# A three-part decoder layer on one core: two hardware loops written out as straight code, with waits on constants

**Trace summary.** The page is one execution under the profiler, slowest core; times in us unless marked ns, Lnnn a source line. Parts: engine busy times, 40 slices in busy tenths (PEclk is TensorE's granted clock), DMA queues, the critical chain, the costliest instruction groups (busy, mean ns, idle before and its releaser), DMA issues. The chain is left out here.

```text
span 1353.0 us, 20711 instructions
## 1 busy us (share of the span) xinstructions
PE 1285.0 (95%) x7036; PEld 668.9 (49%) x7036; DVE 814.5 (60%) x1981; ACT 573.6 (42%) x1408; POOL 521.3 (39%) x528
## 2 busy tenths in 40 slices
PE   4779999999999999999999999999997998989996
PEld 1335445545545544554554554455543554545553
DVE  4657428535644852743663474284576887877875
ACT  3544314224422431432442343144386665656662
POOL 0314503421430350342243044034215776767764
PEclk9989999999999999999999999999998999999999
DMA  8430110011011011001101101102210121111111
GB/s 292 151 121 1 32 62 1 8 24 63 1 32 63 1 32 64 1 16 42 37 1 32 62 1 32 62 1 80 80 36 1 48 63 48 47 51 59 47 40 40
DMA packets 62576, 63.52 MB, mean 47 GB/s; under 512 B 42512, under 2 KB 43280, under 8 KB 60560
## 3 DMA queue, kind: packets, MB, share of 16 engines
q1 hardware_dynamic: 62480, 62.32, 14.8%
HBM read 36.09 MB, written 16.78 MB: 39 GB/s over the span
## 5 line engine op out<-in xcount | busy, mean ns | idle before, releaser
L70 PE MATMUL bank<-xT,in_w 128*128 128x512 f16 x512 | 195.0, 381 | 16.4 <-DVE in_w L471 16.3
L71 PE MATMUL bank<-xT,in_w 128*128 128x512 f16 x512 | 194.8, 381 | 0.0
L72 PE MATMUL bank<-xT,in_w 128*128 128x512 f16 x512 | 194.8, 380 | 0.0
L1071 POOL TENSOR_TENSOR hsum<-hh 128x512 f32<-128x512 f32 x8 | 10.2, 1274 | 319.1 <-DVE hh L949 319.1
L1071 POOL TENSOR_TENSOR hsum<-hsum,hh 128x512 f32<-128x512 f32 x48 | 61.1, 1273 | 174.3 <-DVE hh L949 174.3
L821 ACT ACTIVATE work<-bank 128x512 f16<-128x512 f32 x64 | 37.3, 583 | 173.4 <-PE bank L72 173.4
L953 DVE SCALAR_TENSOR_TENSOR hT<-hh,hT 128x512 f16<-128x512 f32 x64 | 74.3, 1160 | 44.5 <-ACT hT L843 44.5
L843 ACT ACTIVATE hT<-hh 128x512 f16<-128x512 f32 x64 | 40.3, 630 | 139.3 <-DVE hh L949 139.3
L70 PE MATMUL bank<-hT,conv_fc_w 128*128 128x512 f16 x256 | 97.0, 379 | 0.0
L71 PE MATMUL bank<-hT,conv_fc_w 128*128 128x512 f16 x256 | 97.0, 379 | 0.0
L72 PE MATMUL bank<-hT,conv_fc_w 128*128 128x512 f16 x256 | 97.0, 379 | 0.0
(11 more groups left out here) (253 smaller groups left out, 3269.5 us busy)
## 6 DMA issues: line engine op xcount, KB each, us to landing
xs<-in_x_dram SPq DMA_DIRECT2D x8, 1024.0 KB, 5.2
x_scratch<-xs SPq DMA_DIRECT2D x8, 1024.0 KB, 4.0
out_dram<-xs SPq DMA_DIRECT2D x32, 256.0 KB, 2.0
xs<-x_scratch SPq DMA_DIRECT2D x24, 256.0 KB, 3.0
stage<-in_in_wT_dram SPq DMA_DIRECT2D x3, 1024.0 KB, 13.3
stage<-in_fc_wT_dram SPq DMA_DIRECT2D x2, 1024.0 KB, 9.4
raw<-in_out_wT_dram SPq DMA_DIRECT2D x2, 1024.0 KB, 13.7
raw<-in_cproj_w_dram SPq DMA_DIRECT2D x1, 2048.0 KB, 18.4
```

Source lines behind the costliest of these rows:

```text
L70: pe.matmul(out, l_hi, r_hi, start=start and n == 0, stop=False)
L71: pe.matmul(out, l_hi, r_lo, start=False, stop=False)
L72: mm = pe.matmul(out, l_lo, r_hi, start=False, stop=stop and n == last)
L1071: pool.tensor_tensor(hsum[:, :], first_h, hh[:, g % 2, :], ALU.add)\
```

**Timings so far.**

- time, median of 3 runs: 1353.49 us (1353.1 to 1353.72)
- profiled execution: its own time, its span: 1354.81 us, 1353.0 us
- mean granted TensorE clock: 0.985
- instructions in the profile: 20711
- TensorE (PE) busy: 1285.0 us, 95%
- VectorE (DVE) busy: 814.5 us, 60%
- ScalarE (ACT) busy: 573.6 us, 42%
- GpSimd (POOL) busy: 521.3 us, 39%
- instruction queues (q8, q14): 96 packets, 1.21 MB

**Computes.**

```python
x = x + _L0_attn_ref(_layernorm(x), ...)    # in_proj, conv over 4 taps, SiLU gate, norm, fc, cproj, out
x = x + _L0_xattn_ref(_layernorm(x), ctx_1024, mask, ...)
x = x + _L0_ffn_ref(_layernorm(x), Wg, We, be)
...
p = hidden_states @ in_proj_w.T
h, gate = (p[..., :I], p[..., I:])
gate = silu(gate)
conv = conv_general_dilated(hc, conv_w, ..., feature_group_count=G) + conv_b[None, :, None]
h = transpose(conv, (0, 2, 1)) * gate
hn = _layernorm(h, ln_g, ln_b)
m = silu(hn @ fc_w.T + fc_b) @ cproj_w.T + cproj_b
return (m + h) @ out_w.T
...
probs = softmax(where(attention_mask, q @ k * scale, -1e30))
return (probs @ v) @ Wo + bo
...
probs = softmax(h @ Wg); best = argmax(probs)
locations = cumsum(one_hot(best), axis=0) - 1.0      # a token past its expert's capacity is dropped
out = gate * kept * (h @ We + be)
```

**Modification.** The seven `Fori` loops (five engines of the first stage, and `steps`, which serves the five engines of the last stage) become Python loops, which the program writes out when it is built. The same work is issued in the same order. `b` and the step numbers are now plain integers everywhere, so every wait is on a constant, addresses are constants, and the tests for `isinstance(b, int)` fall away. The hunks left out are those of the other engines of the first stage, with the same edit.

```diff
--- before.py
+++ after.py
@@ -751,7 +751,7 @@
             pe.wait_ge(p_vec, 1)
             for half in range(HALVES):
                 tile(0, half)
-            with pe.Fori(1, B - 1) as b:
+            for b in range(1, B - 1):
                 for half in range(HALVES):
                     tile(b, half)
             for half in range(HALVES):
...
@@ -1187,7 +1187,7 @@
             for k in range(BSUBS):
                 body(0, k, lambda d: k - d)
             loaded(eng)
-            with eng.Fori(1, B) as b:
+            for b in range(1, B):
                 for k in range(BSUBS):
                     body(b, k, lambda d: b * BSUBS + (k - d))
             for k in range(STEPS_TAIL):
@@ -1204,7 +1204,7 @@
                 if real(y):
                     sp.wait_ge(yb_done, y + 1)
                     sp.dma_start(out_v[(b - 1) * BSUBS + k], xr[:, k, :]).then_inc(out_stored[k], 16)
-                if not isinstance(b, int):
+                if 0 < b < B:
                     sp.wait_ge(out_stored[k], 16 * b)
                     sp.dma_start(xr[:, k, :], x1_dram[b * HALVES + k // SUBS, :, k % SUBS, :])\
                       .then_inc(x1_landed[k], 16)
@@ -1225,12 +1225,12 @@
                         for c in range(chunks)]
 
             def batch_of(w, b):
-                return w[:, b] if isinstance(b, int) else w[:, bass.ds(b, 1)].rearrange("p b t k n -> p (b t) k n")
+                return w[:, b]
 
             def step(b, k, j):
                 p, t, s, w, y = j(PV_AT), j(T2_AT), j(S_AT), j(WE_AT), j(Y_AT)
                 if real(p):
-                    if isinstance(b, int) and p == 0:
+                    if p == 0:
                         pe.wait_ge(p_evac, ALL_JOBS)
                     pe.wait_ge(pr_done, p + 1)
                     at_least(pe, pt_lo, p)
...
@@ -1429,7 +1429,7 @@
                 if fresh(l):
                     slot = (k - LN2_AT) % RING
                     lb = b if k >= LN2_AT else b - 1
-                    if isinstance(lb, int) and lb == 0:
+                    if lb == 0:
                         dve.wait_ge(x_landed[1], 16 * (B + 1))
                     else:
                         at_least(dve, x1_landed[slot], 16 * lb)
@@ -1496,9 +1496,9 @@
                     dve.wait_ge(ri_done, s + 1)
                     at_least(dve, pr_done, s - 1)
 
-                    dve.tensor_scalar(rw[:, (k - S_AT) % 2, :], ri[:, :], attends[:, bass.ds(s, 1)], None,
+                    dve.tensor_scalar(rw[:, (k - S_AT) % 2, :], ri[:, :], attends[:, s:s + 1], None,
                                       ALU.mult).then_inc(rw_done, 1)
...
```

More of the change, by code:

```diff
@@ L615, in a_sp @@
                 tile(0, half, x_v[1, half])
-            with sp.Fori(1, B - 1) as b:
+            for b in range(1, B - 1):
                 for half in range(HALVES):
@@ L860, in a_act @@
                 tile(0, half)
-            with act.Fori(1, B - 1) as b:
+            for b in range(1, B - 1):
                 for half in range(HALVES):
@@ L1032, in a_dve @@
                 tile(0, half)
-            with dve.Fori(1, B - 1) as b:
+            for b in range(1, B - 1):
                 for half in range(HALVES):
@@ L1096, in a_pool @@
                 tile(0, half)
-            with pool.Fori(1, B - 1) as b:
+            for b in range(1, B - 1):
                 for half in range(HALVES):
@@ L1243, in step @@
                     sb_ = b if k >= S_AT else b - 1
-                    if isinstance(b, int) and s == 0:
+                    if s == 0:
                         pe.wait_ge(p_evac, VW_JOB + 9)
@@ L1273, in step @@
                     x3 = x3T[:, (k - WE_AT) % 2]
-                    if isinstance(b, int) and w == 0:
+                    if w == 0:
                         pe.wait_ge(c_lo, 2)
@@ L1332, in step @@
                     normalise(p, k % 2, xr[:, (k - PV_AT) % RING, :], xn3, rs3, nb3, nb3_done, t3_tr, xn3_done)
-                if isinstance(b, int) and s == 2:
+                if s == 2:
                     split_weights()
```

**Outcome.** Change in run time: -0.61%.

| | before | after |
|---|---|---|
| time, median of 4 runs | 1353.61 us | 1345.44 us (1344.46 to 1346.58) |
| span of the profiled execution | 1353.0 us | 1344.5 us |
| instructions in the profile | 20711 | 20032 |

The ratio is 0.9939, with a 95% interval of 0.9921 to 0.9956: the kernel became 8.2 us faster, with 6.0 to 10.7 us as the bounds by the interval.

What follows compares the result with a forecast made beforehand. The prediction took TensorE to bound the first stage and a ring through VectorE, GpSimd and ScalarE the last. Its terms summed as 1353.5 - 9.5 - 0.5 = 1343.5 us, between 1339.5 and 1347.5 us.

Steps and rivals of the forecast that it cites:

- the ring: Last stage: a ring through VectorE, GpSimd and ScalarE sets the period of a step, 9.71 us within a turn.
- The size of the jump: Last stage's loop: three disturbed periods exceed 9.71 us by 4.75 us for one jump; two jumps cost 9.5 us.
- its one jump: First stage's loop, where TensorE sets the pace: removing the jump back was put at 0.5 us, an estimate.
- the arithmetic on registers: Last stage's steps: nothing counted for its removal; a tenth of a microsecond a step would give 2.4 us more.
- The rival: Last stage: fetching straight code pauses VectorE 1.2 us in each of 16 steps, giving 1362.7 us; chance of slower 0.04.
- The sum: Whole kernel: 1353.5 us less 9.5 us for last-stage jumps and 0.5 us for the first stage, 1343.5 us.

**Why the prediction was right, and where it was only nearly so.**

**The main cause.** The kernel became 8.2 us faster because VectorE's program of the last stage no longer jumps back. Before, its loop of three turns jumped twice, and at each jump VectorE stood still, first for 3.0 us and then, a few instructions later, for 1.1 to 1.3 us, with nothing that it waited for. With VectorE alone written out in that stage, and every other loop kept, the kernel took 1344.5 us, against 1345.44 us for the whole change and 1353.7 us before. The last stage works in steps of 9.71 us, and the time of 25 steps, the loop's 24 and one more, fell from 252.91 to 243.66 us in that run, and to 243.46 us with the whole change.

**The path.** The prediction said that a ring through VectorE, GpSimd and ScalarE sets the period of a step, beside a TensorE that was busy for 95.45 of 100 us. That VectorE's pauses reach the end of the kernel held. That the ring sets the 9.71 us is not shown, and the trace of before speaks for TensorE: within a turn it was busy for 59.19 of 60 us, and most of what it lacked in the longer stretch it lost at a jump (26.39 of 30 us from 1120 to 1150 us). No run made TensorE's own work shorter, so what sets the undisturbed period stays open. TensorE, ScalarE and GpSimd jump as well, but neither ScalarE, GpSimd nor TensorE's matmuls show a wait for issue in the last stage, and with VectorE straight their loops leave a difference of 0.2 us.

**The size of the jump.** It was predicted as 4.75 us, as the excess of the three disturbed periods behind the first jump over 9.71 us, and 9.5 us for two. The second jump has 11.75, 11.68 and 10.13 us, an excess of 4.43 us, so the two make 9.18 us; the 25 steps became 9.45 us shorter, and the remaining 0.27 us is spread over other steps. That 9.5 us came so near is in part chance. VectorE's two pauses come to 4.37 us at the first jump, and the first of them takes the place of a wait of 0.93 us that an undisturbed step has. TensorE shows where the rest lies. Its waits and three of its matmuls behind the first jump of the kernel before:

```profile
1125.92 0.38 PE L70 MATMUL bank<-conv_fc_w,prT 128*128 x1 [1.10 <-DVE prT L1422]
...
1131.18 0.17 PE L70 MATMUL bank<-wg_w,x3T 128*128 128x8 f16 x1 [2.52 <-DVE kv L1457]
...
1131.70 0.38 PE L71 MATMUL bank<-we_w,x3T 128*128 128x512 f16 x1
...
1132.92 0.63 PE L72 MATMUL bank<-we_w,x3T 128*128 128x512 f16 x1
1133.34 0.63 PE L70 MATMUL bank<-we_w,x3T 128*128 128x512 f16 x1
```

It waited for VectorE for 1.10 and 2.52 us, and then its granted clock fell from 2.4 to 1.2 GHz for a while: nine matmuls took 3.63 us, from 1132.13 to 1135.76 us, where nine at the full clock, 0.215 us apart, take 1.9 us. The waits and the 1.7 us lost to the clock come to 5.3 us; TensorE idles for some 0.4 us in three undisturbed steps anyway, which leaves 4.9 us against the 4.75 us of the periods. So the prediction had the size from the periods, without the low clock behind the second pause that makes up a part of it. With everything else written out, and the head of VectorE's loop placed at slot 239 of a block of 256 instructions, only the first pause stayed: TensorE waited for 1.08 and 1.17 us at the first jump, its granted clock stayed at 1.00, and a jump cost 2.05 us. That the second pause alone brings on the low clock was not tried with the other loops kept.

**The first stage.** 0.5 us was predicted for its one jump, from TensorE's 0.33 us of idle time between 400 and 510 us. That it came near the measured 0.38 us is luck, since that idle time was not the jump. It lies within a block, well ahead of VectorE's jump at 530.20 us, and is still there after the change, as 0.24 us at 470.80 us. Two lines of the kernel before:

```profile
470.48 0.27 PE L70 MATMUL bank<-work,conv_fc_w 128*128 128x257 f16 x1 [0.33 <-DVE tails L928]
```

```profile
530.20 0.06 DVE L907 MEMSET work<- 128x6 uint32 x1 [2.44 <-issue]
```

VectorE's pause of 2.4 us went as well, and was worth little: between 510 and 620 us TensorE was busy for 109.98 of 110 us in spite of it. The block with the jump became 0.19 us shorter (111.87 to 111.68 us between two marks), and the rest of the 0.38 us lies in other blocks. Between the first and the eighth block's mark the four traces with this stage's loops kept took 784.32 to 784.65 us, and the two with them written out 783.94 us.

**The registers.** The prediction counted nothing for the arithmetic on registers. With the last stage written out but its waits and addresses still worked out from registers, the kernel took 1345.41 us, as fast as with constants (1345.44 us). With all loops and registers kept, and only VectorE's loop moved, the 25 steps took 243.35 us, no longer than the 243.46 us with constants.

**The rival.** That straight code must be brought in all the time, and pauses VectorE by 1.2 us a step, did not come true: the waits after the change show no wait for issue on VectorE in the last stage.

**What was not foreseen.** The sum was 10.0 us and the medians give 8.2 us; the interval of 6.0 to 10.7 us holds both. In the two profiled executions the terms of the sum came to 9.45 + 0.38 = 9.8 us, and 0.44 + 0.83 us were given back outside the loops: up to the first block's mark, and between the eighth block's mark and the last stage's loop. The first is mostly a group of 16 matmuls of the preparation that took 10.00 us and not 9.52, and it is smaller than the spread of the six traces, in which the time up to that mark goes from 146.71 to 148.66 us. The second has to do with TensorE's clock. Between the stages TensorE waits 3.3 us for VectorE, and in the kernel before another time, 2.5 us, for GpSimd. Busy time in two stretches (length, PE, PEld, DVE, ACT, POOL, granted clock, DMA share, GB/s), first of the kernel before and then of the kernel after:

```profile
1014.50:1019.20 4.70, 2.76 (x12) 1.09 (x12) 1.79 (x5) 2.76 (x16) 3.48 (x4) 1.00 0.00 0
1020.60:1023.00 2.40, 2.40 (x8) 0.91 (x6) 0.33 (x2) 2.40 (x14) 1.47 (x2) 0.51 0.00 0
```

```profile
1014.50:1019.20 4.70, 4.62 (x11) 1.64 (x12) 1.14 (x4) 2.76 (x16) 3.48 (x4) 0.50 0.00 0
1020.60:1023.00 2.40, 2.40 (x13) 1.09 (x12) 0.70 (x2) 1.63 (x10) 1.51 (x2) 1.00 0.00 0
```

Before, the matmuls behind the first wait ran at the full clock (2.4 GHz) and a part of those behind the second at half of it (1.2 GHz). After, it was the other way round, and the first group, on which VectorE then waits, took 5.3 us (1014.58 to 1019.88 us) in place of 2.8. That this alone makes the 0.83 us was not tried. The time from the eighth block to the loop's first step was 113.07 us in both traces that show a granted clock of 0.83 from 1005 to 1025 us (after the change, and with VectorE alone looped), and 112.11 to 112.51 us in the other four, which show 0.91 there, the kernel before among them. So in these six traces it goes with where the low clock falls. It goes as well with the first stage's loops: the two traces of 113.07 us have them written out, the other four have them kept. No run separates the two, so writing out the first stage may itself have cost these 0.6 to 1.0 us, about as much as the 0.4 to 0.7 us that it won.

**Why VectorE and no other.** Its loop is 325 instructions long in the built program, ScalarE's 164 and GpSimd's 127; TensorE's has 595, and no run here shows why it did not pause. With all loops kept, and only the head of VectorE's loop placed at slot 16 of a block of 256, so that the body crosses one block boundary, the kernel took 1344.68 us: no pause at either jump, and ten packets fewer on the instruction queues (86 against 96). So the pause is no price of jumping as such. That it is the fetch of code that is no longer at hand fits the packets: the whole change fetched 101, and with VectorE alone looped at slot 239, which makes the program shorter, it was 107. The Trainium skill, Runtime: NRT & Kernel Launch, Instruction fetch mechanics, says that instructions come in blocks of 256, that most engines hold two of them, and that a jump to a target outside these waits for a fetch. The traces agree, with pauses of 3.09 and 2.81 us where the body begins at slot 239 and none where it begins at slot 16. That the loop of the kernel before began only a few slots ahead of a block's end is a guess from its second pause a few instructions behind the head; the slot itself was not read, and no run has brought the second pause back.

**What to carry to other kernels.**

Where an engine pauses at its jumps and others wait for it, writing out its loop is worth the excess of the disturbed periods at each jump: read them from the starts of one instruction in the timeline, and count every disturbed period behind the jump, not the one pause: here TensorE's waits and a fall of its clock came behind it. Read each jump by itself: the two here cost 4.75 and 4.43 us. Before writing out all of it, try the one engine with the pause, or only the place of its loop's head: here either gave the whole gain (9.2 and 9.1 us by the medians), and the arithmetic on registers was worth nothing that could be measured.

**What the runs showed of the hardware that I had not expected.**

- The price of a jump back depends on where the loop's head lies: none with VectorE's head at slot 16, against 4.7 us in the kernel before, with the same loops. At slot 239, with the other engines' loops written out, it was 2.05 us.
- A pause of 3.04 us and one of 1.33 us on VectorE cost 4.75 us: TensorE waited 1.10 and 2.52 us for it, and then ran at 1.2 GHz for nine matmuls. With waits of 1.08 and 1.17 us its granted clock stayed at 1.00.
- After a wait of 3.3 us between the stages, TensorE's 12 matmuls ran at a granted clock of 1.00 in one trace and at 0.50 in the other, with the same matmuls in the same order.
- The profile has 679 fewer instructions (20032 against 20711), and the period of a step stayed at 9.71 us.
